# Flamingo layer pair with two expert stages on one core: the down bias in the first expert loop, a shorter merge, and expert choice in two groups of tiles

## The chip, the cores and the metric

The kernel runs on one core of one Trainium2 chip. The metric is the device time in microseconds of one execution, as the median of several runs. A core has TensorE (PE in the profile), VectorE (DVE), ScalarE (ACT), GpSimd (POOL) and the sync engine SyncE (SP), which here only issues DMA transfers. Each engine works through its own instruction stream in order; semaphores tie the streams together.

## The reference, cut to what matters

Sixteen sequences of 128 tokens with 256 features (2048 tokens) pass four stages. `g_x` and `g_f` are two learned gates each, `ctx` a second input of the same shape.

```python
x = x + tanh(g_x[0]) * long_conv_mix(layernorm(x), k, skip, ctx, ctx)        # FFT convolution, 8 heads
x = x + tanh(g_f[0]) * moe_top4(layernorm(x), gate, w_gate, w_up, w_down, b_gate, b_up, b_down)
x = x + tanh(g_x[1]) * attention(layernorm(x), memory=ctx, mask)             # one batch row at a time
x = x + tanh(g_f[1]) * moe_top8_threshold(layernorm(x), gate, gate_up, down)
```

The two expert stages have 32 experts each. The first takes the 4 best experts of a token by its router logits, weighs them with a softmax over the four, and adds the expert's down bias to its output:

```python
logits = x @ gate_w.T + gate_b
topk_logits, topk_idx = top_k(logits, 4)
w = softmax(topk_logits)
outs = ((up + 1) * gate * sigmoid(1.702 * gate)) @ w_down[e] + b_down[e]     # gate, up with biases, clipped
y = sum_k outs_k * w_k
```

The second takes the 8 best by softmax probability, keeps of these only as many as reach 0.8 of the sum of the eight (cumulative sum over the eight in order), renormalises, and has no biases.

## The kernel before, in words

Tokens lie as 16 tiles of 128 (`NT = 16`, P = 128, D = 256, NE = 32 experts). The stages follow each other, and the five engines' streams are written by hand, one function per engine (`@block.tensor` and so on). In each stream the calls come in the order `prepare(0)`, `experts(0)`, merge and attention, `prepare(1)`, `experts(1)`. `s` is the dictionary of a stage's semaphores; `wait(eng, sem, n)` is skipped where n is a constant of 0 or less. On VectorE `link(...)` makes an instruction raise a counter and the stream wait for it, so that the next one sees its result.

**Routing, `prepare(m)`.** For m = 0 TensorE transposes the normalised tiles in pairs (`all_transposes`, L937), ScalarE and VectorE in turn copy them out (L735, L1351), and TensorE multiplies with the router (`logits`, L957, lag of two pairs). VectorE does its four copies, then `parameters()` (L1207: a reduction of the mask, small constants, and 1 added to the up bias), then waits for all logits, adds the router bias (L1362), takes the eight highest of each of 16 tiles (MAX8, L1375), replaces them by a mark (L1397), compares (L1400, `mask_e`), and goes on to count rows per expert and to lay out a table of work tiles. After the logits TensorE runs seven warming products of ones (`keep_warm(7)`, L971), then waits for the mask and adds it up over partitions (L973), and later makes the tables (L981 to L995). GpSimd ranks the chosen experts (`ranks`, L545). For m = 1 the logits come from the attention stage, VectorE waits for all eight pairs of tiles (`s["l"]` = NQ = 8), subtracts the maximum, ScalarE takes the exponential (L743), and VectorE normalises, takes the maxima, forms cumulative sums in seven linked steps (L1387), cuts at the threshold and replaces. SP writes the normalised rows and the weights to a table in HBM (L337, L353).

Two fp32 biases `b_gate`, `b_up` are kept in `in_bp` as a rounded upper part (rows 0 to 31, ScalarE L739) and the rest (rows 32 to 63, VectorE L1467), in the type fp32r, which TensorE takes in one pass.

**Expert loop, `experts(m)`.** A work item v is two tiles of 128 rows, each of one expert; in this run the first loop has 40 items. A loop over steps runs all engines as a pipeline; in step v each does several items at different lags. Buffers and PSUM banks alternate by the parity of the item (`p`). GpSimd issues the gathers of item v-1 (L582, two) and the scatters of item v-6 (L595, two). VectorE does `mark(v)` (L1497), `index(v-1)` (L1506 to L1516), `first_half(v-4)` (L1525, L1528), `weigh(v-6)` (L1557: two instructions that multiply the outputs of down by the router weight and free the bank) and `second_half(v-4)`. TensorE does, in this order,

- `find_rows(v-1)`: row search for a gather (L1018), which waits for VectorE's index of the item before,
- `x_turn(v-3)`: transposes of the gathered rows (L1027),
- `gate_up(v-4)`: for each of two tiles a bias product, `sel` by `in_bp` (L1050), and the products with the weights (L1052),
- `h_turn(v-5)` (L1060),
- `down(v-6)` (L1074), which waits until `weigh` of the item two before it has freed its bank 6 or 7.

ScalarE does `x_turned(v-3)`, `sigmoid(v-4)`, `h_turned(v-5)` and `keep_weights(v-2)`, which also makes `sel`, the one-hot selection of an item's experts (L781). Before the first loop TensorE waits for the weights and for `s_bias` = 3 and then runs four warming products (L1104).

The first layer writes each row's four results to their own places in HBM (`y_table`). The down bias is not in the loop: after it TensorE turns the 2048 x 32 routing weights (L1114), ScalarE copies them out (L824), and in the merge TensorE multiplies them with the down biases pair by pair (`bias`, L1119, into bank 1).

**Merge and attention.** It runs over NQ = 8 pairs of tiles q, again as a pipeline with lags (`pairs(w, (do, lag), ...)`). SP loads the results of each pair (L365, 1 MB each) and, after the first and the fifth, half of `memory` (L369, 1 MB each), which lies behind the weights. GpSimd adds the four rows of results of a pair in three steps (`sum_rows`, L629) and turns variances into scales (`scales`, L637 to L640: `scales(1)` ahead of attention, `scales(2)` ahead of the second routing). Its order in iteration w is: two adds of pair w+1, `scales(1)` of w, `scales(2)` of w-2, third add of w+1; ahead of all it copies `home_rows` (L646). VectorE adds the bias product and the sum of rows into X and takes the moments (`add_rows`, L1591), adds the readout (L1621), and masks the scores (L1635). ScalarE normalises (L835), takes exponentials (L848) and copies turned tiles; TensorE turns, multiplies scores (L1141), turns the probabilities (L1149), reads out (L1157), turns for routing (L1166) and makes the second router's logits (L1175, all in bank 0), and last in its iteration the next pair's bias products (L1122). ScalarE's order is `turned_attn` (lag 2), first normalise (1), `turned_route` (3), `turned_x` (1), second normalise (2), exponential (1).

## Time and profile before

| | us |
|---|---|
| median of 3 runs | 775.7 (775.14 to 776.54) |
| profiled execution, its own time | 774.35 |
| its span, first to last instruction | 772.6 |
| mean granted TensorE clock | 0.921 |
| TensorE busy (share of span) | 608.2 (79%) |
| VectorE busy | 506.0 (65%) |
| GpSimd busy | 506.9 (66%) |
| ScalarE busy | 241.1 (31%) |

A row of the timeline is: start in us from the span's start, duration, engine, line of the kernel, operation, what it writes and reads, how many in a row; in brackets the idle time of the engine before it and what ended that. The granted clock is a share of full speed: 1.00 is 2.4 GHz, 0.50 is 1.2 GHz. Matmuls are pipelined, so that the records of neighbours overlap.

### The profile page before, as it was taken

How to read it: one execution, taken by the hardware profiler on the slowest of the kernel's cores; microseconds unless marked ns; L12 is line 12 of the kernel's file. 1: busy time of each engine (PE TensorE's matmuls, PEld its weight loads, DVE VectorE, ACT ScalarE, POOL GpSimd, SP SyncE). 2: the span in 40 equal slices, each digit the busy share in tenths (PEclk: the TensorE clock that was granted, in tenths of full speed). 3: DMA queues.
4: the chain of work that ended last, by engine and by line, in shares of the span. 5: the costliest groups of instructions: out<-in, count | busy, mean ns of one | idle time of the engine just before them, and what ended most of it. 6: DMA issues, size and time to landing. Idle time of an engine off the chain costs nothing.

```text
span 772.6 us, 13938 instructions
## 1 busy us (share of the span) xinstructions
PE 608.2 (79%) x3096; PEld 465.4 (60%) x3097; DVE 506.0 (65%) x1523; ACT 241.1 (31%) x785; POOL 506.9 (66%) x497
## 2 busy tenths in 40 slices
PE   4989999676877788787774776677999999999920
PEld 1444554643766666666652555534799888888820
DVE  5999998596777877878851566266556555555212
ACT  4441120140533334334321454302343333333200
POOL 5889996043677777777764986102468888888750
PEclk9999999898999999999986599568999999999985
DMA  8990003553232322222327933741244444444448
GB/s 280 398 382 0 1 10 154 152 147 79 76 103 76 96 74 82 82 83 90 96 84 297 401 138 126 243 112 38 63 76 77 79 81 80 72 78 74 74 45 326
DMA packets 49522, 96.98 MB, mean 126 GB/s; under 512 B 16964, under 2 KB 38085, under 8 KB 47184
## 3 DMA queue, kind: packets, MB, share of 16 engines
q1 hardware_dynamic: 30256, 62.35, 23.2%
q0 software_dynamic: 19200, 34.21, 20.1%
q8 instruction: 14, 0.23, 0.1%
q14 instruction: 20, 0.16, 0.1%
q10 hardware_dynamic: 32, 0.02, 0.0%
HBM read 71.65 MB, written 32.01 MB: 134 GB/s over the span
## 4 chain that ended last, share of the span: by engine, by line
DVE 25%; PE 19%; issue 19%; POOL 14%; DMA 13%; DVEq 5%; ACT 3%; SPq 1%; POOLq 0%; ACTq 0%
DMA acc<-X,idx_y 5%; PE bank L1043 4%; DVE scratch L1557 3%; DVEq L302 2%; POOL X L582 2%; DMA X<-table,idx_x 2%; POOL fold L514 2%; PE bank L1069 2%; POOL acc L598 2%; DVE xn L1508 2%; DVE found L1511 2%; POOL X L507 2%; PE bank L1052 2%; DVE vT L1535 1%; DMA wts<-y_table 1%
## 5 line engine op out<-in xcount | busy, mean ns | idle before, releaser
L598 POOL DMA_INDIRECT acc<-X,idx_y x60 | 95.5, 1592 | 25.1 <-issue 13.1
L582 POOL DMA_INDIRECT scratch<-table,idx_x x80 | 83.7, 1046 | 32.4 <-issue 22.1
L595 POOL DMA_INDIRECT y_table<-scratch,idx_y x80 | 80.6, 1008 | 28.0 <-issue 16.5
L902 PE MATMUL bank<-scratch,toep 128*128 128x512 f32 x192 | 88.7, 608 | 5.2 <-POOL scratch L498 2.5
L1043 PE MATMUL bank<-wts,scratch 128*128 x480 | 85.0, 330 | 2.2 <-issue 1.6
L1052 PE MATMUL bank<-wts,scratch 128*128 x320 | 81.9, 384 | 0.0
L582 POOL DMA_INDIRECT X<-table,idx_x x60 | 62.8, 1046 | 28.7 <-issue 14.9
L1043 PEld LDWEIGHTS bank<-wts,scratch 128*128 128x128 f32 x480 | 77.3, 190 | 7.0 <-issue 6.9
L902 PEld LDWEIGHTS bank<-scratch,toep 128*128 128x128 f32 x192 | 34.9, 193 | 48.3 <-issue 34.0
L1052 PEld LDWEIGHTS bank<-wts,scratch 128*128 128x128 f32 x320 | 55.9, 193 | 5.6
L1069 PE MATMUL bank<-wts,scratch 96*128 x240 | 56.7, 379 | 0.2 <-issue 0.2
L1018 PE MATMUL bank<-big,toep 128*128 x160 | 27.9, 297 | 28.3 <-DVE scratch L1516 18.3
L788 ACT ACTIVATE vT<-fold 128x256 f32<-128x256 f32 x40 | 16.7, 416 | 106.2 <-DVE fold L1525 106.2
L1557 DVE TENSOR_SCALAR X<-bank,X 128x256 f32<-128x256 f32 x60 | 26.3, 480 | 34.1 <-PE bank L1069 34.1
L1018 PEld LDWEIGHTS bank<-big,toep 128*128 128x128 f32 x160 | 21.2, 189 | 43.1 <-issue 43.0
L1069 PEld LDWEIGHTS bank<-wts,scratch 96*128 96x128 f32 x240 | 43.2, 190 | 5.2 <-issue 0.4
L776 ACT ACTIVATE X<-X (+1 forms) x120 | 24.6, 205 | 68.8 <-DMA X<-table,idx_x 67.1
L1497 DVE TENSOR_SCALAR toep<-iota_f,base,starts 16x128 f32<-16x128 f32 x80 | 26.5, 391 | 27.3 <-issue 27.3
L1074 PE MATMUL bank<-wts,mixed 128*128 x160 | 42.3, 389 | 0.0
L1298 DVE TENSOR_TENSOR prod<-bank,cols 128x512 f32<-128x512 f32 x64 | 40.9, 679 | 0.3 <-PE bank L902 0.3
L1013 PEld LDWEIGHTS bank<-big,scratch 128*128 128x128 f32 x240 | 32.1, 196 | 11.0 <-issue 9.8
L1013 PE MATMUL bank<-big,scratch 128*128 x240 | 33.2, 282 | 6.4 <-DVE scratch L1492 5.2
(258 smaller groups left out, 1353.5 us busy)
## 6 DMA issues: line engine op xcount, KB each, us to landing
wts<-in_experts SPq DMA_DIRECT2D x4, 3072.0 KB, 20.5
wts<-in_experts SPq DMA_DIRECT2D x4, 2560.0 KB, 9.4
wts<-y_table SPq DMA_DIRECT2D x8, 1024.0 KB, 13.0
table<-big SPq DMA_DIRECT2D x8, 512.0 KB, 3.1
cols<-in_ctx_cols SPq DMA_DIRECT2D x4, 512.0 KB, 8.4
big<-in_ctx_rows SPq DMA_DIRECT2D x4, 512.0 KB, 9.3
wts<-rev SPq DMA_DIRECT2D x4, 512.0 KB, 10.2
acc<-no_row SPq DMA_DIRECT2D x1, 2048.0 KB
```

Source lines behind the costliest of these rows:

```text
L582: g.indirect_dma_start(out=xt[:, p, t, :], out_offset=None, in_=table[m], in_offset=bass.IndirectOffsetOnAxis(ap=idx_x[:, p, t:t + 1], axi ...
L595: g.indirect_dma_start(out=y_table, out_offset=to, in_=y[:, p, t, :], in_offset=None, bounds_check=end, oob_is_err=False).then_inc(s[f"sc{ ...
L598: g.indirect_dma_start(out=acc[t], out_offset=to, in_=y[:, p, t, :], in_offset=None, bounds_check=end, oob_is_err=False, compute_op=ALU.add)\
L902: mm = t_.matmul(bank[n][:, :], toep[:, p, (lh - k) * P:(lh - k + 1) * P], kv[:, p, k, half * 512:(half + 1) * 512], start=(k == 0), stop= ...
L1013: mm = t_.matmul(bank[1][:, t * WT:(t + 1) * WT], marks_2[:, p, t, u, :], big[:, ds(e[n] * WT, WT)], start=(u == 0), stop=(u == 1))
L1018: mm = t_.matmul(bank[1][:, t * WT:(t + 1) * WT], marks[:, p, t, :], big[:, ds(e[t] * WT, WT)], start=True, stop=True)
L1043: mm = t_.matmul(bank[2 + p][:, t * 2 * P:t * 2 * P + 2 * I], xT_2[:, p, t * KB + k, u, :], wts[:, ds(e[n] * width + k * 2 * I, 2 * I)], s ...
L1052: mm = t_.matmul(dst, xT[:, p, (t * KB + k) * P:(t * KB + k + 1) * P], wts[:, ds(e[t] * width + k * 2 * I, 2 * I)], start=False, stop=(k = ...
L1069: mm = t_.matmul(bank[6 + p][:, t * D:(t + 1) * D], hT_2[0:I, p, t, u, :], wts[0:I, ds(e[n] * width + 4 * I, D)], start=(u == 0), stop=(u ...
L1074: mm = t_.matmul(bank[6 + p][:, t * D:(t + 1) * D], hT[0:I, p, t, :], wts[0:I, ds(e[t] * width + 4 * I, D)], start=True, stop=True)
L1298: v.tensor_tensor(prod[:, lh, half * 512:(half + 1) * 512].rearrange("p (n j) -> p n j", j=G), bank[n][:, :].rearrange("p (n j) -> p n j", ...
L1557: last = v.tensor_scalar(y[:, p, t, :], bank[6 + p][:, t * D:(t + 1) * D], wt_rows[:, ds(2 * v_ + t, 1)], None, ALU.mult)
```

## The change

- **Down bias.** It is loaded twice into `down_raw` and split like the input biases into `down_b` in fp32r (ScalarE copy after its last step of `prepare(0)`, VectorE subtraction after all of its `prepare(0)`, `s_bias` 4 and 5). `down_pair` is `down_b` with zeros beside it. A new TensorE function `down_bias(v-5)` comes first in each step: a product of 512 columns that opens the bank (bias for the first tile, zeros for the second) and one of 256 for the second tile. The wait for `weigh` moves from `down` to it, and `down` accumulates on top. `sel` is made by a ScalarE function of its own, `select(v-3)`, last in its step. TensorE waits for `s_bias` = 5 ahead of its warming products.
- **Merge.** The turning of the weights and the bias products are gone. GpSimd adds ranks 0, 1 and 2, 3 in one instruction of twice the width, VectorE adds both halves into X. In the iteration w = 0 GpSimd does `scales(1)` of pair 0 before it waits for pair 1, and copies `home_rows` after that. The first half of `memory` has a place of its own (`prod`) and is loaded ahead of the first expert loop, the second half after the fifth pair's results.
- **Routings.** In the first, VectorE does parts of `parameters()` between its copies and takes maxima and replacements of tiles 0 to 7 while the products of the others run. In the second it does tiles 0 to 11 (all steps) and then 12 to 15, whose logits lie in bank 1; ScalarE takes the first group's exponential ahead of its last `turned_route`.

```diff
@@ SP
                 if m == 0:
+                    for n in range(2):
+                        sp.dma_start(down_raw[n * NE:(n + 1) * NE, :], down_bias0).then_inc(s_par2, 16)
                     moved = x_moved.rearrange("(t i b) d -> b i t d", t=NT, i=G)
...
                 sp.wait_ge(N[m]["tab"], 2)
+                if m == 0:
+                    sp.wait_ge(s_bias, 5)
+                    sp.dma_start(memory[0], ctx_batch[0:NB // 2, :, :].rearrange("b s d -> s b d")).then_inc(s_mem[0], 16)
...
-                        if q % 4 == 0:
+                        if q == NQ // 2:
...
@@ GpSimd
-                pool.wait_ge(s["l"], 1)
+                pool.wait_ge(s["l"], 2)
...
+            def sum_rows(q, p):
+                two = y_rows[:, 2 * q:2 * q + 2, :, :]
+                pool.wait_ge(s_sums[q], 16)
+                g.tensor_tensor(two[:, :, 0:2, :], two[:, :, 0:2, :], two[:, :, 2:4, :], ALU.add).then_inc(C["hm"], 1)
...
-            pool.wait_ge(s_sums[0], 16)
-            g.tensor_copy(home_rows, home_f[:, :].unsqueeze(2).to_broadcast([P, NT, NE])).then_inc(C["hm"], 1)
             for w in range(-1, NQ + 2):
-                pairs(w, (sum_rows(2), -1), (sum_rows(1), -1), (scales(1), 0), (scales(2), 2), (sum_rows(0), -1))
+                if w == 0:
+                    scales(1)(0, 0)
+                    sum_rows(1, 1)
+                    g.tensor_copy(home_rows, home_f[:, :].unsqueeze(2).to_broadcast([P, NT, NE])).then_inc(C["home"], 1)
+                    continue
+                pairs(w, (sum_rows, -1), (scales(1), 0), (scales(2), 2))
@@ ScalarE
+                if m == 0:
+                    act.wait_ge(s_par2, 16 * 8)
+                    a.activation(down_b[0:2 * NE, :], down_raw, ACT.Copy).then_inc(s_bias, 1)
...
+                def select(v, p):
+
+                    e = experts_of(ACTIVATION, v)
+                    wait(act, s["db"], v - 1)
+                    for t in range(2):
+                        last = a.activation(sel[:, p, t, :], eye2[:, ds(e[t], 1)].to_broadcast([P, P]), ACT.Copy)
+                    last.then_inc(s["sel"], 1)
...
+                    if m == 0 and due(v, over, 3):
+                        select(v - 3, 1 - p)
...
             for w in range(NQ + 3):
+                if w == NQ + 2:
+                    act.wait_ge(N[1]["e0"], 1)
+                    a.activation(lg[:, 0:NT - 4, :], lg[:, 0:NT - 4, :], ACT.Exp).then_inc(N[1]["e1"], 1)
@@ TensorE
                 if m == 0:
-                    pe.wait_ge(s_bias, 3)
+                    pe.wait_ge(s_bias, 5)
...
                 def down(v, p, e):
                     pe.wait_ge(s["htc"], v + 1)
-                    wait(pe, s["y"], v - 1)
                     if m == 1:
+                        wait(pe, s["y"], v - 1)
...
-                                       wts[0:I, ds(e[t] * width + 4 * I, D)], start=True, stop=True)
+                                       wts[0:I, ds(e[t] * width + 4 * I, D)], start=False, stop=(t == 1))
...
+                def down_bias(v, p):
+
+                    wait(pe, s["y"], v - 1)
+                    t_.matmul(bank[6 + p][:, :], sel[:, p, 0, :], down_pair[:, :, :], start=True, stop=False)
+                    mm = t_.matmul(bank[6 + p][:, D:2 * D], sel[:, p, 1, :], down_b[:, :], start=False, stop=False)
+                    mm.then_inc(s["db"], 1)
...
+                    if m == 0 and due(v, over, 5):
+                        down_bias(v - 5, 1 - p)
                     if due(v, over, 1):
                         find_rows(v - 1, 1 - p, of(1))
...
-            def bias(q, p):
-                wait(pe, C["add"], q)
...
@@ VectorE
+                if m == 0:
+                    first, second = slice(0, NT // 2), slice(NT // 2, NT)
+                    turned(1)
+                    validity()
+                    turned(3)
+                    parameters()
+                    turned(5)
+                    v.memset(routed[:, :, NE:], NONE[m])
+                    biased(0)
+                    turned(7)
+                    link(v.memset(top[:, first, K:8], NONE[m]))
+                    take(first)
+                    biased(1)
+                    link(v.memset(top[:, second, K:8], NONE[m]))
+                    take(second)
                 else:
...
+                    v.memset(routed[:, :, NE:], NONE[m])
+                    for of in (slice(0, NT - 4), slice(NT - 4, NT)):
+                        probabilities(of)
+                        highest(of)
+                        keep_to_threshold(of)
+                        take(of)
...
             prepare(0)
+            dve.wait_ge(s_bias, 4)
+            v.tensor_tensor(down_b[NE:2 * NE, :], down_raw[NE:2 * NE, :], down_b[NE:2 * NE, :].bitcast(fp32),
+                            ALU.subtract).then_inc(s_bias, 1)
             experts(0)
...
-                link(v.tensor_tensor(two, two, bank[1][:, :], ALU.add))
-                dve.wait_ge(C["hm"], 3 * q + 4)
+                dve.wait_ge(C["hm"], q + 1)
                 by_two = two.rearrange("p (j d) -> p j d", j=2)
-                v.tensor_tensor(by_two, by_two, y_rows[:, 2 * q:2 * q + 2, 0, :], ALU.add).then_inc(C["add"], 1)
+                link(v.tensor_tensor(by_two, by_two, y_rows[:, 2 * q:2 * q + 2, 0, :], ALU.add))
+                v.tensor_tensor(by_two, by_two, y_rows[:, 2 * q:2 * q + 2, 1, :], ALU.add).then_inc(C["add"], 1)
```

`turned(n)` is the copy of pair n, `biased(n)` the bias add and the maxima of half n, `highest` the maxima, `take` the replacements, `keep_to_threshold` the sums and the cut, and `probabilities` the softmax of a group, all as they stood before but over the group's tiles.

## Rows read from the trace of the kernel before

**Rows 1.** Busy time by stretch: us, TensorE, its loads, VectorE, ScalarE, GpSimd, clock, DMA share, GB/s.

```profile
187.00:410.00 223.00, 178.47 (x990) 145.54 (x988) 167.51 (x550) 82.85 (x284) 164.35 (x160) 0.98 0.28 85
```

**Rows 2.** Groups by line, 200 to 385 us: count | busy, mean ns | idle before, releasers.

```profile
L595 POOL DMA_INDIRECT y_table<-scratch,idx_y x67 | 67.8, 1011 | 20.5 <-issue 13.8 <-DVE idx_x L1514 6.7
...
L1050 PE MATMUL bank<-in_bp,sel 128*128 128x256 f32 x70 | 29.4, 420 | 0.0
```

**Rows 3.** One line's instructions, first loop: ns least/median/most, first and last start.

```profile
L1557 DVE TENSOR_SCALAR scratch<-bank,scratch x80: 474/478/485, 204.9 to 404.6; 128x256 f32<-128x256 f32 x80
```

**Rows 4.** Timeline of VectorE in the first loop.

```profile
304.90 0.22 DVE L1516 TENSOR_SCALAR scratch<-found 128x2 f32 x1
...
384.88 0.88 DVE L1557 TENSOR_SCALAR scratch<-bank,scratch 128x256 f32<-128x256 f32 x2 [0.28 <-PE bank L1074]
```

**Rows 5.** Timeline of TensorE in the first loop, one step.

```profile
300.56 0.71 PE L1018 MATMUL bank<-big,toep 128*128 x4 [1.39 <-DVE scratch L1516]
...
303.72 1.03 PE L1074 MATMUL bank<-wts,mixed 128*128 x4
305.26 0.71 PE L1018 MATMUL bank<-big,toep 128*128 x4 [0.51 <-DVE scratch L1516]
```

**Rows 6.** Timelines of VectorE and TensorE in the first routing.

```profile
157.72 1.59 DVE L1375 MAX8 top<-scratch 128x8 f32<-128x32 f32 x16
...
162.37 0.69 DVE L1400 TENSOR_TENSOR skipv<-scratch 128x512 f32<-128x512 f32 x1
...
179.56 0.18 DVE L1480 COPY starts<-bank 16x32 f32<-16x32 f32 x1
...
154.75 6.17 PE L889 MATMUL bank<-ones 128*128 128x512 f32 x14
...
178.72 5.65 PE L889 MATMUL bank<-ones 128*128 128x512 f32 x8 [0.27 <-DVE in_bp L1467]
```

**Rows 7.** Timelines of ScalarE and VectorE in the second routing.

```profile
500.62 1.09 ACT L835 ACTIVATE big<-X,shift,rstd 128x256 f32<-128x256 f32 x2 [4.85 <-POOL shift L640]
...
512.21 1.54 DVE L1387 TENSOR_TENSOR tcum<-tcum 128x16 f32<-128x16 f32 x7
...
517.52 0.69 DVE L1400 TENSOR_TENSOR skipv<-scratch 128x512 f32<-128x512 f32 x1
```

**Rows 8.** Timelines of GpSimd, VectorE and ScalarE at the merge's start.

```profile
414.89 0.61 POOL L646 COPY wts<-home_f 128x512 f32<-128x512 f32 x1 [6.21 <-DMA wts<-y_table]
415.65 3.94 POOL L629 TENSOR_TENSOR wts<-wts 128x512 f32<-128x512 f32 x3 [0.15 <-POOL wts L646]
421.91 2.61 POOL L629 TENSOR_TENSOR wts<-wts 128x512 f32<-128x512 f32 x2 [2.33 <-DMA wts<-y_table]
...
419.69 0.69 DVE L1599 TENSOR_TENSOR X<-X,wts 128x512 f32<-128x512 f32 x1 [6.94 <-POOL wts L629]
...
422.55 0.69 DVE L1596 TENSOR_TENSOR X<-X,bank 128x512 f32<-128x512 f32 x1 [1.10 <-PE bank L1122]
...
426.31 1.09 ACT L835 ACTIVATE toep<-X,shift,rstd 128x256 f32<-128x256 f32 x2 [15.47 <-POOL shift L640]
```

**Rows 9.** Busy time by stretch, two pairs of the merge; columns as in rows 1.

```profile
451.50:459.40 7.90, 5.28 (x35) 4.21 (x35) 5.39 (x18) 4.32 (x12) 7.13 (x12) 0.99 0.86 332
...
485.30:494.90 9.60, 7.52 (x32) 6.74 (x31) 3.21 (x11) 4.22 (x11) 1.42 (x4) 0.50 0.83 276
```

**Rows 10.** The chain of waits in a step of the first loop: start, us.

```profile
207.73 0.12 PE bank L1050
...
208.93 0.88 PE bank L1074 x4
...
209.84 0.04 DVE scratch L1557
```

**Rows 11.** One line's instructions: GpSimd's adds in the merge, as in rows 3.

```profile
L629 POOL TENSOR_TENSOR wts<-wts x24: 1259/1265/1784, 415.6 to 473.3; 128x512 f32<-128x512 f32 x24
```

**Rows 12.** Timeline of TensorE in the merge, after its pause.

```profile
450.57 0.44 PE L1149 MATMUL bank<-ident,scratch 128*128 128x128 f32 x2 [2.62 <-ACT scratch L848]
```

More of the change, by code:

```diff
@@ L1156, in readout @@
                 for j in range(2):
[L1157 removed]
+                    mm = t_.matmul(bank[5 + p][:, j * D:(j + 1) * D], attnT[p][:, j, :], memory[2 * q // (NB // 2)][:, (2 * q + j) % (NB // 2), :],
                                    start=True, stop=True)
@@ L1174, in route @@
                     for k in range(KB):
-                        mm = t_.matmul(bank[0][:, b * NE:(b + 1) * NE], routT[p][:, k, j, :], rt[1][:, k * NE:(k + 1) * NE],
+                        mm = t_.matmul(bank[0 if b < NT - 4 else 1][:, b * NE:(b + 1) * NE], routT[p][:, k, j, :], rt[1][:, k * NE:(k + 1) * NE],
                                        start=(k == 0), stop=(k == KB - 1))
                 mm.then_inc(N[1]["l"], 1)
-            for w in range(-1, NQ + 3):
-                pairs(w, (turn_attn, 2), (turn_route, 3), (readout, 2), (turn_x, 1), (route, 3), (scores, 1), (bias, -1))
+            for w in range(NQ + 3):
+                pairs(w, (turn_attn, 2), (turn_route, 3), (readout, 2), (turn_x, 1), (route, 3), (scores, 1))
             prepare(1)
@@ new lines, in take, with turned, biased @@
+                def take(of):
+                    for t in range(of.start, of.stop):
+                        last = v.match_replace(taken[:, t, :], top[:, t, :], routed[:, t, :], GONE[m])
+                    link(last)
+                def turned(n):
+                    dve.wait_ge(s["tr"], n + 1)
+                    v.tensor_copy(xT_all[:, :, 2 * n * P:2 * (n + 1) * P],
+                                  bank[4 + n % 4][:, :].rearrange("p (k n) -> p k n", k=KB)).then_inc(s["xv"], 1)
+                def biased(n):
+                    dve.wait_ge(s["l"], n + 1)
+                    for c in range(2 * n, 2 * n + 2):
```

143 lines of the change are left out of this document (51 added, 92 removed).

## The prediction

> **What bounds the kernel now.** I read the busy time by stage first: first routing (131 to 187 us), first expert loop (to 410), merge and attention (to 505.5), second routing (to 540), second expert loop. In the first loop no engine is full by that view (TensorE 178 of 223 us, GpSimd 164) [rows 1], so it is waits and order that decide, and each stage has its own limit. The change touches all but the last.
>
> *First expert loop.* The groups by line [rows 2] give 67 scatter issues with 20.5 us of idle before them, 0.3 us each, put down to issue or to an index long ready: GpSimd never waits for another engine in steady state. Four issues per step (two gathers, two scatters) of about 1.02 + 0.3 us make 5.3 us, and the weigh instruction agrees: it ran 80 times, twice per item, the first at 204.9 [rows 3], and item 34 starts at 384.88 [rows 4], so 34 intervals of 5.29 us. TensorE needs less: a step runs from its first product at 300.56 to the end of the down product at 304.75 [rows 5], 4.19 us, and then it waits 0.51 us for VectorE's index before the next row search at 305.26. It has 1.1 us per step to spare on average.
>
> *Routings.* The last logits end where the warming products start, at 154.8 to 154.9; these last until 160.92. VectorE picks maxima from 157.72, replaces, and makes the mask from 162.37. Later TensorE starts four warming products at 178.72, once the bias pair is ready; they take 5.65 us, and the first row search stands behind them [rows 6]. In the second routing the last logits are there at 505.5, and the mask begins at 517.52, with seven linked cumulative sums (1.54 us) on the way [rows 7].
>
> *Merge.* Pair 0 has landed by 414.89; GpSimd copies, adds in three steps to 419.6, VectorE adds at 419.69 and its moments are ready at 421.45 (422.55 less 1.10 waited). But GpSimd has by then gone on to pair 1, waited for its transfer and added twice until 424.5, so the scales of pair 0 let ScalarE start only at 426.31 [rows 8]. From there a pair takes 7.9 to 9.6 us, with the granted clock at 0.99 in one and 0.50 in another [rows 9].
>
> **The change, part by part.**
>
> *1. First routing.* The reduction of the mask and the parameters, which stand between the last logits and the bias add (most of the 2.8 us to 157.72), move into VectorE's waits on transposes; half of the bias adds, maxima and replacements run before the last logits. Left after 154.9 is the second half: a tail of the first half's replacements 0.4, bias 0.4, eight maxima 0.8 (half of 1.59), fill and eight replacements 1.5 (half of the 3.06 from 159.31 to 162.37): mask at 158.1 instead of 162.37 [rows 6], 4.2 us earlier. The ones product that waits for it stands behind the warming products, which leaves 3.6 us of this to VectorE's chain. At the far end the bias pair for down is new: ScalarE's 64x256 copy is hidden behind VectorE, but VectorE's subtraction now comes after its last preparation step (ends 179.74), and the four warming products wait for it, not for the first bias pair: in the old clock they would start at 180.4, not 178.72, 1.7 us later [rows 6]. Net 3.6 - 1.7 = -1.9 us. Bounds: -3.6 (the 1.7 hidden) and -1.0. The two small loads go into SP's queue ahead of sixteen issues, whose copies are back well before the table write that SP sends next; half of the memory load moves ahead of the loop and collides with nothing longer than the first gathers: 0 each, at worst 0.5 together.
>
> *2. First expert loop.* Two products join each step: 512 and 256 columns on the reduced-precision path. The chain of waits prices a 256-column one at 0.12 us in the stream [rows 10], so the pair is 0.36; by its own record of 0.42 [rows 2] it would be up to 1.2. By work alone this fits into the 1.1 us spare and costs 0. What counts is the wait. The bias for item v-5 opens a bank that item v-7 held, so in step v it waits for the weighing of v-7; and v-7's down product was the last thing TensorE did in step v-1. Before, the wait stood with the down product, at the end of step v and for v-8, weighed long ago. Now it stands at the head, with the row search, transposes and gate product of four other items queued behind it. So TensorE and the weighing alternate: down ends 209.81, weighing starts 209.84 [rows 10]; it lasts 0.88 [rows 4]; VectorE to TensorE is 0.14 us (index ready 305.12, product 305.26 [rows 4, 5]), and I take 0.2, since here nothing is queued ahead. In sum a step is 4.19 + 0.36 + 0.03 + 0.88 + 0.2 = 5.66 us against 5.29. GpSimd (5.3) and VectorE (about 5.3) fit below it. 34 intervals x 0.37 = +12.6; the drain, whose steps are short, pays the handoff once or twice, +1; clock dips that lay in TensorE's spare now show, +1. Together +14 us. Bounds: +5 (5.45 per step: part of the pair hidden in the weight load, handoff at 0.14) and +24 (6.0: the pair at 0.7, between the two prices). ScalarE's selection moves to the end of its step with a second register load; the product needs it 1 us later than it is ready: 0.
>
> *3. Merge, start.* Turning the weights and the first bias products go; they lay beside the last scatters, 0. GpSimd's 3.94 us for three adds [rows 8] becomes one add of twice the width, at most 2 x 1.265 [rows 11]; the copy moves away. Moments of pair 0: 414.9 + 2.5 + two adds 1.4 + 1.0 = 419.8; scales come next in GpSimd's order, 1.7: ScalarE starts at 421.5 against 426.31, -4.8 us. Bounds -6 and -3.5.
>
> *4. Merge, cadence.* The loop's limit is not the sums but a circle: readout, add, moments (VectorE), scales (GpSimd), normalise and exponential (ScalarE), turn and readout (TensorE). Fewer adds don't shorten it. Two things lengthen it. The bias products end TensorE's burst in each pair; without them its pause, 2.62 us before a turn [rows 12], grows by a microsecond. The last pairs, which already have none, run at 0.50 and 9.6 us, the others at 7.9 when the clock is full [rows 9]. If three full pairs drop to about 8.9, +3. Bounds 0 and +7. The Trainium skill (TensorE: Matmul & The Clock Gate, "Loop structure matters more than you think") says that a loop nest which lets TensorE wait between products runs it cold. By that rule alone every pair would take the 9.6 us, +7. Second, both of VectorE's adds now read SBUF twice while GpSimd's double-width add runs. GpSimd's add stretches from 1.265 to 1.784 us in the record [rows 11], so something is shared; I take 0.3 us in six pairs, +2 (bounds 0 and +4). The Trainium skill (SBUF — State Buffer, "SBUF: two separate sides") makes it an exclusive lock for a whole instruction; by that alone an add could lose 2.5 us where it comes second.
>
> *5. Second routing.* Twelve tiles are chosen while the last two products run, but cannot go past the exponential, which stands behind ScalarE's last normalise at 500.62 [rows 7]: VectorE goes on at 502.3, needs 8.0, then 5.5 for four tiles (the seven sums and the links cost nearly as much as for sixteen). Mask at 515.8, -1.7; the ones product then follows a shorter pause at a higher clock, -0.8. Together -2.5; bounds -3 and -1.
>
> Sum: -1.9 + 14 - 4.8 + 5 - 2.5 = **+9.8 us**. The profiled execution took 774.35 (span 772.6), the median is 775.7, 0.2% above it: 784 to 785.5. I say 784.5.
>
> **The rivals.**
>
> *A, forecast, 0.6:* the loop is tied to the weighing at 5.55 to 5.85 us: 779 to 791.
>
> *B, other side, 0.2:* the wait at the head hides: VectorE reaches the weighing at once and the pair lies in weight loads and the sequencer's 1 us between steps, so the loop stays under about 5.4 us per step. For it: TensorE is idle there already. Against: the order 4.19 + 0.88 is 5.07 without bias or any handoff, 0.22 below the present period, and the pair alone is 0.36. Price: loop +0 to +4, rest -4 to -9: 768 to 774. It decides at 5.36 us per step (the other parts sum to -4.2, the drain and dips take 2, and 2.2 / 34 is 0.07), or at 5.5 if the merge's cadence stays as it is: below that the gains win.
>
> *C, 0.15:* the head wait is dearer (5.9 or more), since index, gather and gate product start late and VectorE in turn waits for the gate product before it weighs: loop +22, total 792 to 797.
>
> *D, 0.05:* the merge clock gives back all that its start gains and routing gains drown in the warming products, with the loop as in A: 788 to 793.
>
> **Numbers.** Likeliest 784.5. The range 770 to 793 takes in A, most of B and D, and the lower end of C. Two tenths of a per cent (1.6 us) is what a measurement can tell from no change: faster 0.19, same 0.06, slower 0.75.
>
> **What would show it.** Right: weigh instructions 5.65 us apart; TensorE's idle time in the loop put down to the weighing, ahead of the new bias product and not of the row search; GpSimd's gaps in the loop above 0.3 us. ScalarE's first normalise 6.6 us after the first pair has landed, not 11.4. The first mask 4 us sooner after the last logits, the row search only 2 us sooner; the second mask 10.3 us after its last logits instead of 12. Wrong: a loop still at 5.3 us with GpSimd gapless, or merge pairs of 7 us.

## The result and the profile after

The changed kernel takes **796.4 us** (median of 4 runs, 794.2 to 798.3) against 775.7 on the same chip: ratio 1.0265, interval 1.0237 to 1.0293. It is slower, as forecast, but by twice the forecast's +9.8, and outside its range. The profiled execution took 794.2 us, its span is 792.5, 19.9 longer than before. By the same marks in both traces (each is the start of the instruction, of the first one where a pair of tiles has several):

| stretch | before | after | difference | forecast |
|---|---|---|---|---|
| start to first row search | 184.21 | 182.06 | -2.15 | -1.9 |
| first row search to first weigh | 20.69 | 23.91 | +3.2 | 0 |
| first to last weigh | 199.35 | 214.62 | +15.3 | +14 |
| last weigh to first normalise | 22.06 | 16.94 | -5.1 | -4.8 |
| first normalise to last router product ("stretch of the merge") | 77.26 | 85.97 | +8.7 | +5 |
| last router product to mask | 13.95 | 12.94 | -1.0 | -1.7 |
| mask to end | 255.08 | 256.06 | +1.0 | -0.8 |

The forecast's -2.5 for the second routing is split as its text has it: 1.7 up to the mask, 0.8 at the ones product behind it. A profiled execution is one of several, and a stretch of the same code differs between them: mask to end takes 254.5 to 256.8 us in the other executions with this second loop, so that the +1.0 tells nothing.

**Loop.** The groups by line from 187 to 420 us (idle time and its releaser at the end of a row) answer to [rows 2]:

```profile
L595 POOL DMA_INDIRECT y_table<-scratch,idx_y x77 | 77.7, 1009 | 32.7 <-issue 19.0 <-DVE scratch L1581 9.1 <-DVE idx_x L1538 4.6
L1054 PE MATMUL bank<-in_bp,sel 128*128 128x256 f32 x80 | 33.2, 414 | 3.3 <-ACT sel L786 2.1 <-issue 1.2
L786 ACT ACTIVATE sel<-eye 128x128 fp32r x80 | 20.3, 300 | 18.3 <-issue 12.7 <-PE bank L1086 5.6
L1085 PE MATMUL bank<-down_pair,sel 128*128 128x512 f32 x40 | 20.1, 501 | 42.7 <-DVE scratch L1581 42.7
```

TensorE now stands 42.7 us, 1.07 us an item, for the weighing, ahead of the new bias product (L1085): the row that the prediction asked for. GpSimd's scatters wait for others too. A step on TensorE's timeline, beside [rows 5]:

```profile
303.34 0.50 PE L1085 MATMUL bank<-down_pair,sel 128*128 128x512 f32 x1 [1.09 <-DVE scratch L1581]
303.68 0.28 PE L1086 MATMUL bank<-down_pair,sel 128*128 128x256 f32 x1
303.80 0.61 PE L1022 MATMUL bank<-big,toep 128*128 x4
304.25 0.60 PE L1031 MATMUL bank<-ident,scratch 128*128 128x128 f32 x4
304.60 0.36 PE L1054 MATMUL bank<-in_bp,sel 128*128 128x256 f32 x1
...
306.86 1.03 PE L1078 MATMUL bank<-wts,mixed 128*128 x4
309.13 0.50 PE L1085 MATMUL bank<-down_pair,sel 128*128 128x512 f32 x1 [1.24 <-DVE scratch L1581]
...
310.38 0.36 PE L1054 MATMUL bank<-in_bp,sel 128*128 128x256 f32 x1
```

The weighing between the down product and the next pair is

```profile
308.20 0.87 DVE L1581 TENSOR_SCALAR scratch<-bank,scratch 128x256 f32<-128x256 f32 x2
```

The down product ends at 307.89, the weighing runs from 308.20 to 309.07, and the pair starts at 309.13, 0.46 us ahead of the row search. From the ninth weigh to the 35th a step is 5.69 us, where it was 5.26. What that view doesn't show is a second tie just below the first. ScalarE's row here is

```profile
309.75 0.51 ACT L786 ACTIVATE sel<-eye 128x128 fp32r x2 [0.51 <-PE bank L1086]
```

so the selection ends at 310.26, and the gate product that reads it starts at 310.38. (The bias pair at 309.13 is not what held it, though the row names it: this selection, the 22nd, needs only the 20th pair done, and that one ran from 303.34.) In the step before there was more room: a selection ready at 304.06 for a product at 304.60. While the loop fills, the selection is late and the first weigh with it:

```profile
193.11 0.36 PE L1054 MATMUL bank<-in_bp,sel 128*128 128x256 f32 x1 [0.79 <-ACT sel L786]
...
197.90 0.36 PE L1054 MATMUL bank<-in_bp,sel 128*128 128x256 f32 x1 [1.30 <-ACT sel L786]
...
202.62 0.36 PE L1054 MATMUL bank<-in_bp,sel 128*128 128x256 f32 x1 [1.03 <-issue]
```

**Merge.** GpSimd's first sum and scales, then VectorE, beside [rows 8]:

```profile
430.81 2.34 POOL L625 TENSOR_TENSOR wts<-wts 128x1024 f32<-128x1024 f32 x1 [6.20 <-DMA wts<-y_table]
435.84 0.24 POOL L632 TENSOR_SCALAR var_e<-mv 128x2 f32<-128x2 f32 x1 [2.69 <-DVE mv L1634]
...
437.46 2.34 POOL L625 TENSOR_TENSOR wts<-wts 128x1024 f32<-128x1024 f32 x1
439.75 0.61 POOL L644 COPY wts<-home_f 128x512 f32<-128x512 f32 x1
440.32 2.78 POOL L625 TENSOR_TENSOR wts<-wts 128x1024 f32<-128x1024 f32 x1
```

```profile
439.83 1.06 DVE L1624 TENSOR_TENSOR X<-X,wts 128x512 f32<-128x512 f32 x1 [4.09 <-POOL wts L625]
440.93 2.72 DVE L1625 TENSOR_TENSOR X<-X,wts 128x512 f32<-128x512 f32 x1
...
444.63 0.39 DVE L1661 SCALAR_TENSOR_TENSOR scratch<-mask_u,bank 128x256 f32<-128x256 uint8 x1
```

The first normalise comes at 437.53, 6.7 us after the first pair landed, not 11.4. But the first mask of scores comes 7.1 us behind it, where it was 5.1: VectorE waits for GpSimd's second sum, and its own second add, 0.69 us elsewhere, takes 2.72 beside GpSimd's third sum. Later even an instruction on 128x2 numbers is held:

```profile
453.61 2.34 POOL L625 TENSOR_TENSOR wts<-wts 128x1024 f32<-128x1024 f32 x1
```

```profile
454.45 1.53 DVE L1667 TENSOR_SCALAR smax<-smax 128x2 f32<-128x2 f32 x1
...
483.15 2.27 DVE L1667 TENSOR_SCALAR smax<-smax 128x2 f32<-128x2 f32 x1
```

The sum and the first of these end within 0.03 us of each other (455.95, 455.98), and so does the second with a sum from 483.06 to 485.40; the same VectorE instruction takes 0.17 us at 463.42, with no sum beside it. The read-outs of successive pairs are 10.29, 9.98, 9.18, 10.29, 8.94, 9.49 and 8.70 us apart, where they were 8.18, 7.74, 8.83, 8.18, 8.68, 8.95 and 9.59.

**Second routing.** VectorE goes on with twelve tiles only behind the exponential, and its seven sums cost nearly as much for four tiles (1.38 us) as for twelve (1.48):

```profile
522.09 0.55 DVE L1358 TENSOR_REDUCE row<-toep 128x12 f32<-128x384 f32 x1 [2.12 <-ACT toep L869]
...
525.83 1.48 DVE L1375 TENSOR_TENSOR tcum<-tcum 128x12 f32<-128x12 f32 x7
...
533.55 1.38 DVE L1375 TENSOR_TENSOR tcum<-tcum 128x4 f32<-128x4 f32 x7
```

### The profile page after: what moved, and what is told of

It reads as the page before. It is cut to its first block, busy times and chain, and to the rows that moved or that the text cites. A ratio compares the mean times of both kernels' runs of the same rounds, so it can differ in the third digit from the quotient of the medians.

```text
span 792.5 us, 13984 instructions
## 1 busy us (share of the span) xinstructions
PE 610.0 (77%) x3112; PEld 472.0 (60%) x3113; DVE 516.3 (65%) x1545; ACT 244.6 (31%) x783; POOL 497.2 (63%) x481
## 3 DMA queue, kind: packets, MB, share of 16 engines
q1 hardware_dynamic: 30304, 62.38, 22.6%
## 4 chain that ended last, share of the span: by engine, by line
PE 34%; DVE 19%; issue 16%; POOL 13%; DMA 11%; ACT 3%; DVEq 3%; SPq 0%; POOLq 0%; ACTq 0%
PE bank L1056 6%; PE bank L1047 5%; DMA acc<-X,idx_y 4%; PE bank L1078 3%; DVE scratch L1581 3%; DMA X<-table,idx_x 3%; PE bank L1073 2%; PE bank L1031 2%; POOL fold L514 2%; POOL X L582 2%; POOL acc L598 2%; PE bank L1156 2%; POOL X L507 2%; PE bank L1085 2%; PE bank L893 1%
## 5 line engine op out<-in xcount | busy, mean ns | idle before, releaser
L582 POOL DMA_INDIRECT scratch<-table,idx_x x80 | 85.0, 1062 | 42.7 <-DVE idx_x L1538 22.2
L595 POOL DMA_INDIRECT y_table<-scratch,idx_y x80 | 80.6, 1008 | 33.6 <-issue 19.9
L1073 PE MATMUL bank<-wts,scratch 96*128 x240 | 58.4, 388 | 0.4 <-issue 0.4
L1581 DVE TENSOR_SCALAR X<-bank,X 128x256 f32<-128x256 f32 x60 | 26.3, 479 | 40.9 <-PE bank L1073 40.9
L1085 PE MATMUL bank<-down_pair,sel 128*128 128x512 f32 x40 | 20.1, 501 | 42.7 <-DVE scratch L1581 42.7
L1085 PEld LDWEIGHTS bank<-down_pair,sel 128*128 128x128 f32 x40 | 7.5, 187 | 58.0 <-DVE scratch L1581 57.9
L1581 DVE TENSOR_SCALAR scratch<-bank,scratch 128x256 f32<-128x256 f32 x80 | 35.0, 479 | 7.6 <-PE bank L1078 7.6
```

The source lines that it names most:

```text
L582: g.indirect_dma_start(out=xt[:, p, t, :], out_offset=None, in_=table[m], in_offset=bass.IndirectOffsetOnAxis(ap=idx_x[:, p, t:t + 1], axi ...
L595: g.indirect_dma_start(out=y_table, out_offset=to, in_=y[:, p, t, :], in_offset=None, bounds_check=end, oob_is_err=False).then_inc(s[f"sc{ ...
L1073: mm = t_.matmul(bank[6 + p][:, t * D:(t + 1) * D], hT_2[0:I, p, t, u, :], wts[0:I, ds(e[n] * width + 4 * I, D)], start=(u == 0), stop=(u ...
L1085: t_.matmul(bank[6 + p][:, :], sel[:, p, 0, :], down_pair[:, :, :], start=True, stop=False)
L1581: last = v.tensor_scalar(y[:, p, t, :], bank[6 + p][:, t * D:(t + 1) * D], wt_rows[:, ds(2 * v_ + t, 1)], None, ALU.mult)
```

## The experiments

Ratios are to the kernel before, on the same chip. "Loop" is first to last weigh, "stretch" that of the merge, both from the profiled execution; "fill" is first row search to first weigh.

| kernel | median us | ratio [interval] | fill | loop | stretch |
|---|---|---|---|---|---|
| before | 775.7 | 1 | 20.7 | 199.4 | 77.3 |
| changed | 796.4 | 1.0265 [1.0237, 1.0293] | 23.9 | 214.6 | 86.0 |
| bias after gate | 800.1 | 1.0317 [1.0294, 1.0340] | 26.3 | 216.8 | 85.9 |
| select early | 790.7 | 1.0197 [1.0161, 1.0232] | 20.6 | 213.0 | 86.1 |
| both ("loop edits") | 779.5 | 1.0041 [1.0020, 1.0062] | 22.6 | 200.3 | 85.8 |
| before + head wait | 782.6 | 1.0100 [1.0078, 1.0123] | | 207.8 | 76.4 |
| loop edits + two adds | 776.6 | 1.0008 [0.9985, 1.0031] | | | 83.2 |
| loop edits + filler | 773.7 | 0.9993 [0.9964, 1.0021] | | | 82.8 |
| loop edits + both of these | 771.3 | 0.9954 [0.9940, 0.9968] | | | 80.9 |
| changed + wide filler | 791.9 | 1.0203 [1.0176, 1.0231] | | 214.6 | 83.0 |

Medians are of 4 to 10 executions, stretches of one. That limits the fill above all: the granted clock dips in it in some executions. With both loop edits it takes 22.6 us where the clock is 0.76 from 190 to 195 us, and 21.0 in the execution of "loop edits + two adds", whose loop is the same, at 1.00. Without a dip it is 20.7 before, 23.9 changed, 20.6 with the selection early and 21.0 with both edits.

### The loop

**Bias after gate.** In TensorE's `step`:

```diff
-                    if m == 0 and due(v, over, 5):
-                        down_bias(v - 5, 1 - p)
                     if due(v, over, 1):
                         find_rows(v - 1, 1 - p, of(1))
...
                         gate_up(v - 4, p, of(4))
+                    if m == 0 and due(v, over, 5):
+                        down_bias(v - 5, 1 - p)
```

> The changed kernel, with TensorE's down_bias moved from the head of the step to between gate_up and h_turn, where TensorE anyway waits for VectorE's hidden rows; the same products, the same count. Theory W (the wait at the head binds: TensorE stood 42.7 us in 40 groups behind weigh, and find_rows, x_turn and gate_up stood behind it): the loop goes back from 5.7 to about 5.3 us a step, 38 steps, so 780 to 785 us where the changed kernel has 796.4. Theory P (the products' own time binds, 0.4 us a step on a full TensorE): no gain, 795 to 798. Theory S (ScalarE's selection, which lands 0.1 us ahead of gate_up, is the next bound right behind): only part, 788 to 794, and gate_up then waits on ScalarE.

Measured: 800.1 us, 5.80 us a step. No theory had a loss. The wait for the weighing is gone from TensorE (L1085 idles 0.0), and what stands in its place is the selection:

```profile
306.56 0.60 PE L1031 MATMUL bank<-ident,scratch 128*128 128x128 f32 x4
308.12 0.36 PE L1054 MATMUL bank<-in_bp,sel 128*128 128x256 f32 x1 [0.97 <-ACT sel L786]
```

```profile
305.49 0.42 ACT L793 ACTIVATE vT<-fold 128x256 f32<-128x256 f32 x1 [2.50 <-DVE fold L1549]
305.81 0.37 ACT L804 ACTIVATE mixed<-bank 128x256 f32<-128x256 f32 x1
306.45 0.35 ACT L778 ACTIVATE scratch<-scratch  x2 [0.27 <-issue]
307.23 0.51 ACT L786 ACTIVATE sel<-eye 128x128 fp32r x2 [0.43 <-issue]
```

Gate product, VectorE's first half, sigmoid, `h_turned`, `keep_weights`, selection, gate product of the next item: a ring of one step, that is a closed chain of waits that leads from a step into the next, so that no step can be shorter than it. Before, the selection in step v was for item v-2; now it is for v-3, so the gate product of the very next step needs it, and a whole step of slack is gone. (No run puts the lag back to 2; what the runs move is the selection's place in the step.)

**Bias before gate**: the same pair behind `x_turn`, ahead of `gate_up`.

> The changed kernel, with down_bias moved behind find_rows and x_turn, ahead of gate_up: some 1.0 us of TensorE work now covers most of the 1.1 us wait, but products and wait still stand ahead of gate_up. Theory W: most of the wait is hidden, 5.3 to 5.4 us a step, 781 to 787 us. Theory P: no gain, 795 to 798. If gate_up's lateness (and not find_rows' or x_turn's) is what carried round the loop, then this gives much less than the kernel with the products behind gate_up: 790 to 796 against 780 to 785.

Measured: 797.8 us (1.0294 [1.0262, 1.0325]), 5.77 a step. The wait at the bias product falls from 42.7 to 6.3 us, and the gate product's, for the selection, rises from 3.3 to 13.6: the same exchange. The time is the one that theory P had, the products' own cost; the run with both edits speaks against P.

**Select early.** In ScalarE's `step`, and at the same lag:

```diff
                         x_turned(v - 3, 1 - p)
+                    if m == 0 and due(v, over, 3):
+                        select(v - 3, 1 - p)
                     if due(v, over, 4):
                         sigmoid(v - 4, p)
```

> The changed kernel, with ScalarE's select moved from the end of its step to right behind x_turned, ahead of sigmoid. Theory of the fill (while the loop fills, gate_up stands behind the selection, which stands behind sigmoid, which stands behind the previous gate_up): the first weigh comes 2 to 3 us earlier against the first row search, while the steady step stays near 5.7 us, as the wait for weigh binds there: 793 to 795 us. If the selection also sets the steady step, each of 38 steps gives 0.2 to 0.4 us back: 781 to 788. If sigmoid, now 0.5 us later, sits on the path gate_up, VectorE, sigmoid, VectorE, h_turn, weigh: slower, 798 to 810.

Measured: 790.7 us, as its first theory has it, with a bit more: the fill is back at 20.6 (-3.3), the step is 5.66.

**Both.**

> Both edits: down_bias behind gate_up, select right behind x_turned. If the two faults of the loop are separate: the sum of the two gains alone, 777 to 783 us. If the selection was the bound hidden behind the wait: more than the sum, the step at or under 5.3 us.

Measured: 779.5 us, 5.26 us a step, the step of the kernel before. One edit alone gives +3.7 and -5.7 us; together they give -16.9. The loop was held by two rings of nearly the same length, and opening one shows the other. The products themselves, 0.46 us in TensorE's stream, cost nothing in the step once neither ring binds.

**Before + head wait.** The kernel before, and only

```diff
+                    if m == 0 and due(v, over, 5):
+                        wait(pe, s["y"], v - 6)
                     if due(v, over, 1):
                         find_rows(v - 1, 1 - p, of(1))
```

> The kernel before, with nothing but TensorE's wait for the weighing of v-7 set at the head of the step of the first loop, ahead of find_rows, as down_bias has it; no bias products in the loop. Ring theory (weigh, head wait, find_rows, x_turn, gate_up, h_turn, down, weigh is a ring of one step, and without the 0.4 us of bias products it is 0.4 us shorter than 5.66): the step is 5.26 to 5.35 us, 775 to 779. Rival (a wait at the head costs its stall whatever stands behind it: 0.3 to 0.4 us a step): 5.6 us a step, 786 to 790.

Measured: 782.6 us and 5.53 a step, between the two theories and beyond the first's bounds. The wait alone is 0.27 of the 0.43 us per step. That leaves 0.16 for the pair, but the pair is not that cheap. From its head product to the end of down, TensorE takes 4.19 us here and 4.55 in the changed kernel: the pair adds 0.36. What is dearer here is the handoff: between the end of down and the head product stand 1.34 us on average, in the changed kernel 1.14 (ninth to 31st weigh). A row search that stands at the head starts 0.24 to 0.41 us behind the weighing's end, the pair 0.06. Why, these rows don't say.

```profile
304.46 0.88 DVE L1559 TENSOR_SCALAR scratch<-bank,scratch 128x256 f32<-128x256 f32 x2
```

```profile
303.28 1.03 PE L1074 MATMUL bank<-wts,mixed 128*128 x4
305.69 0.71 PE L1018 MATMUL bank<-big,toep 128*128 x4 [1.38 <-DVE scratch L1559]
...
311.16 0.71 PE L1018 MATMUL bank<-big,toep 128*128 x4 [1.28 <-DVE scratch L1559]
```

### The merge, on the kernel with both loop edits

**Two adds**: GpSimd's 128x1024 sum as two of 128x512.

> The kernel with both loop edits (779.5 us), and GpSimd's sum of a pair as two adds of 128x512 in place of one of 128x1024; the same additions. From the first normalise to the last router product that kernel takes 85.8 us, where the kernel before takes 77.3. Theory L (the one long add of 2.34 us holds VectorE's small instructions, which show 1.1 to 1.5 us in place of 0.16 while it runs, and two adds of 1.2 us hold them half as long): 2 to 4 us less in that stretch, 776 to 778 us. Theory K (the clock lost with the bias products is what made the stretch longer): no change, 779 to 781, the two adds costing 0.1 us each more on a GpSimd that has the time.

**Filler**: a product of `ones` with 128x256 of ones into bank 1, twice a pair, at the bias products' old place; nobody reads the result.

> The kernel with both loop edits, and in the merge two products of ones with 128x256 of ones a pair, at the place where the kernel before has its two bias products; nobody reads what they write. Theory K (the bias products held TensorE's granted clock up in the merge, 0.73 against 0.67 from 420 to 530 us): the clock comes back to 0.72 or more and the stretch from first normalise to last router product shortens from 85.8 by 3 to 7 us: 773 to 777 us. Theory L (GpSimd's longer adds): no gain, 779 to 781, whatever the clock does. If the fillers stand in the way of TensorE's own products: 780 to 783.

**Both of these.**

> The kernel with both loop edits, GpSimd's sum of a pair in two adds, and the two filler products a pair that nobody reads. Apart they took 2.5 and 2.9 us off the 85.8 us from first normalise to last router product. If lock length and clock are two costs: 80.4 us for the stretch and 771 to 773 us. If the pairs' cadence steps between a few levels (the intervals show 8.5, 9.0 and 10.29 again and again) and either edit alone already moves it down one: 82 to 83 us, no gain on the one of the two that has the filler, 773 to 776.

Measured: 776.6, 773.7 and 771.3 us for 779.5; stretch -2.5, -2.9, and -4.9 together (85.8 to 80.9), so the two costs add up, in the medians too (-2.9, -5.8, -8.2). 771.3 us is below the kernel before.

**Mask first**: in round 1, `mask_scores(0)` ahead of `add_rows(1)`.

> The kernel with both loop edits, and in round 1 of the merge alone VectorE masks the scores of pair 0 ahead of adding pair 1. There the mask of pair 0 stands ready scores by 428 us and comes at 430.0, as VectorE waits 4.1 us for GpSimd's second sum and then adds for 3.8 us. Theory O (VectorE's order costs the 2 us by which the mask comes later after the first normalise than before): mask of pair 0 at 428.1, the stretch 1 to 2 us shorter, 777.5 to 778.5 us. Against it: pair 1's add, normalise and turn come 1 us later, and the cadence is set by pair 1's chain: no gain, 779 to 780.5.

Measured: 778.8 us (1.0035 [1.0012, 1.0058]). The mask of pair 0 comes at 5.1 us after the normalise, the 2 us are back, and the stretch is 86.6, not shorter. Its rival's guess, that the cadence hangs on the next pair's chain, fits; no run tests it by itself.

**Three adds**: rows summed on GpSimd as before the change, one add on VectorE, with the filler.

> The kernel with both loop edits and the filler, with the four rows of a token summed as before the change: GpSimd in three adds of 128x512, each behind the last, VectorE in one add. If the new division of the sum (one 2.34 us add on GpSimd, two reads of SBUF by VectorE) is what is left of the longer stretch: the stretch falls from 82.8 to 77 to 79 us, while the first normalise comes 0.5 to 1.5 us later (3.8 in place of 2.34 on GpSimd, 0.7 to 1.1 less on VectorE): 769 to 772 us. If the division is not the cause: the stretch stays at 82 to 84 us and the whole at 774 to 776.

Measured: 775.3 us (0.9986 [0.9963, 1.0010]), stretch 83.5. The new division of the sum is not what is left.

**Bias products cut to 8 columns**, in the kernel before; the bias is left out of the other columns.

> The kernel before, with the two bias products of a pair in the merge cut to 8 columns in place of 256, so that they take next to no time; the bias is left out of the rest of the columns, which are summed from what the bank held. Waits, adds and queues are those of the kernel before. Theory K (the products held the clock): the granted clock from 420 to 510 us falls from 0.71 towards 0.65 and the stretch from first normalise to last router product grows from 77.3 by 2.5 to 5 us: 777.5 to 781 us. If the clock is no cost in the kernel before, as other things set its cadence: 774 to 776.5. If the products stood in the way of others: 771 to 774.

Measured: stretch 83.6, **+6.4 us**, above the expectation; the first row is this run, the second the kernel with filler and two adds:

```profile
428.90:514.40 85.50, 59.29 (x265) 52.69 (x265) 44.91 (x129) 36.56 (x89) 46.96 (x79) 0.60 0.56 205
```

```profile
420.90:503.70 82.80, 52.86 (x265) 42.89 (x266) 51.78 (x151) 36.65 (x90) 43.91 (x75) 0.79 0.60 219
```

(Stretch, TensorE, its loads, VectorE, ScalarE, GpSimd, then the granted clock, 0.60 and 0.79 of 2.4 GHz.) The run's total of 791.8 us can't be compared: with columns of the bias missing, other experts are chosen, and the second expert loop is longer.

**Changed + wide filler**: nothing but two 128x512 products of ones a pair.

> The changed kernel with nothing but the two filler products of 128x512 a pair in the merge, which nobody reads. Theory K (of the 8.6 us that the merge's stretch grew by, the clock is the greater part, as the kernel before loses 6.4 us when its bias products are cut): the stretch goes from 86.0 to 78 to 81 us and the whole from 796.4 to 788 to 791 us. If GpSimd's one long add is the greater part: 83 to 85 us, 793 to 795.

Measured: 791.9 us, stretch 83.0 at a clock of 0.74 for 0.66. The clock is that of the kernel before (0.74), and of the +8.7 only 3.0 are back: less than theory K had (5 to 8), and the most that its rival had.

**One group** in the second routing.

> The kernel with both loop edits, but the second routing chooses its experts in one group of 16 tiles, behind the last router products, as the kernel before does. From last router product to mask the two groups take 12.9 us and the kernel before 13.95. If two groups are worth what the traces say: 1.0 us slower, 780 to 781 us. If they only moved VectorE's work into the merge, where it delays the last pairs: no change or faster, 778.5 to 779.8. By the forecast's term of 2.5 us: 782.

Measured: 778.1 us (1.0028 [1.0007, 1.0049]). Last router product to mask takes 13.88 us for 12.93: the two groups are worth 0.95 us there. In the whole no difference shows.

### Towards a faster kernel

ScalarE's order in a round is second normalise of q-1, then exponentials of q. In the kernel with filler and two adds:

```profile
445.25 1.09 ACT L837 ACTIVATE big<-X,shift,rstd 128x256 f32<-128x256 f32 x2 [4.06 <-POOL shift L636]
446.25 0.38 ACT L850 ACTIVATE scratch<-scratch,smax 128x128 f32<-128x128 f32 x1
```

```diff
-                pairs(w, (turned_attn, 2), (first, 1), (turned_route, 3), (turned_x, 1), (second, 2), (exponent, 1))
+                pairs(w, (turned_attn, 2), (first, 1), (turned_route, 3), (turned_x, 1), (exponent, 1), (second, 2))
```

> The kernel of the two adds and the filler, and in ScalarE's round of the merge the exponentials of a pair ahead of the second normalise of the pair before. Ring theory of the merge (exponential, turn, read-out, VectorE's sum and statistics, GpSimd's scale, second normalise, next exponential: ScalarE stands 2.3 and 4.2 us for GpSimd's scale while the masked scores of the next pair are there 2 us before): each of 7 intervals gives 0.5 to 2 us, stretch 70 to 77 us, 762 to 769 us in all. Rival (the normalise, then later, only delays the router's turn and product, and what the exponentials gain the last pair loses): 770 to 775.

Measured: 769.1 us (0.9915 [0.9888, 0.9941]), at the edge of the ring theory's time, but the stretch is 79.8 where the theory had 70 to 77: 1.1 us less, while the clock fell from 0.79 to 0.67. The same edit alone on the kernel before:

> The kernel before, with nothing but ScalarE's order in the merge: the exponentials of a pair ahead of the second normalise of the pair before. In the changed kernel with its loop edits, two adds and filler this edit took the stretch from 80.9 to 79.8 us. If the ring through GpSimd's scale and the second normalise binds the kernel before as well: stretch 74 to 76.5 us, 771 to 774. If it bound only where GpSimd's wider adds made the scales late: 774.5 to 776.5. If the router's turn, then later, comes to the end: 776 to 779.

Measured: 769.3 us (0.9925 [0.9889, 0.9962]), stretch 73.6, both a little below the theory's bounds: the order binds the old kernel too. Now with fillers of 128x512 on the best version, then four of them, then, on the kernel before with exponentials first and none of the change, each bias product three times:

> The kernel with both loop edits, two adds, and the exponentials ahead of the second normalise (769.1 us, stretch from first normalise to last router product 79.8 us), with its two filler products a pair of 128x512 in place of 128x256. If the granted clock still costs something in the merge: it rises from the 0.85 or less of that stretch and the stretch falls to 77 to 79 us, 766 to 768.5 us. If the fillers, twice as long, now stand ahead of the turns: 80 to 82 us for the stretch, 769 to 771.

> The kernel of 762.1 us (both loop edits, two adds, exponentials first, two filler products of 128x512 a pair) with four of them a pair. The stretch of the merge there is 71.5 us at a clock of 0.83. If more activity still buys clock: 68 to 71 us, 757 to 761. If two already buy what there is and four stand in the way of the turns: 72 to 76 us, 762 to 767.

> The kernel before with the exponentials first (769.3 us, stretch 73.6 us, clock 0.76), and each bias product of the merge issued three times in a row into the same place, so that the result stays. None of the change is in it. Theory K (the clock of the merge follows what TensorE is given there): clock 0.83 or more, stretch 68 to 71 us, 763 to 767 us. If the longer products delay VectorE's first add of each pair: 769 to 773.

Measured: **762.1 us** (0.9819 [0.9780, 0.9858]), stretch 71.5 at a clock of 0.85; 763.7 (0.9858 [0.9836, 0.9881]), stretch 72.5; 768.5 (0.9916 [0.9896, 0.9936]), stretch 70.8 at 0.92. The first gains 7.0 us where its theory had 3 at most. The last lies between its theories: stretch and clock are theory K's, but in the whole it does not differ from the 769.3 us of the same kernel with single bias products. The best, of 762.1 us, beats both kernels: it is the change with both loop edits, two adds, exponentials first and the long filler.

```profile
421.00:494.40 73.40, 53.52 (x267) 37.97 (x266) 46.71 (x151) 36.30 (x90) 45.66 (x75) 0.85 0.68 248
```

## Why the prediction was wrong

- **First routing, right.** -2.15 for -1.9; the warming products wait for `down_pair` as told.
- **Loop, the head wait: right in mechanism and size.** 5.69 us a step for 5.66, +15.3 for +14. The terms hold too: TensorE's part is 4.55 (4.19 + 0.36), and the wait is 1.14 for 1.11, though split otherwise: the weighing starts 0.21 us behind the end of down and not 0.03 (in every other step VectorE is still at other work), and the pair starts 0.06 behind the weighing and not 0.2. With the row search at the head the wait would be 1.34. Rival B fell, since the wait binds; rival C's time holds the result, its mechanism (5.9 us a step) does not.
- **Loop, the selection: the step that failed.** "ScalarE's selection moves to the end of its step with a second register load; the product needs it 1 us later than it is ready: 0." I compared times in a trace of before and missed that the lag went from 2 to 3. It cost 3.3 us in the fill (select early gave them back) and formed a second ring about as long as the first, so that the loop would have stayed slow without the head wait (5.80 us a step with the bias behind the gate product).
- **Merge, start, right.** -5.1 for -4.8.
- **Merge, cadence: too small.** +8.7 for +5, inside the bounds of its two parts (0 to 11). Here the term was mis-sized. Both mechanisms are real: the filler gives back 2.9 to 3.0, two short adds 2.5. With both, the stretch is still 3.6 us above the kernel before, at a higher clock (0.79 for 0.74), and the cause of that stays open; neither the order of the first mask nor the division of the sum is it, and no run undid the move of the `memory` loads. The shares are not fixed either: taking the bias products out of the kernel before costs 6.4, which with the 2.5 would be the whole +8.7. And with exponentials first and the longest extra products in both kernels, the stretches are 71.5 and 70.8, only 0.7 apart. The two cited rules of the Trainium skill come out so. TensorE: Matmul & The Clock Gate ("Loop structure matters more than you think"): this case agrees, the clock of the kernel before falls from 0.74 to 0.60 and the stretch grows by 6.4 us when its bias products are cut short. SBUF — State Buffer ("SBUF: two separate sides"): the trace agrees that it is a lock and no sharing, a VectorE instruction of 0.17 us lasts 1.53 or 2.27 and ends with GpSimd's sum. I had gone below both rules for the likeliest value.
- **Second routing: too large.** The mask came 1.0 us sooner, not 1.7. VectorE went on 1.5 us behind the start of the last normalise as told, but the last four tiles took 6.1 us up to the mask, not 5.5. The ones product still ran at half clock (2.08 us) after a pause of 4.17, so its 0.8 did not come.
- **Second loop: +1.0**, unforecast, and within what the same code differs by from one execution to another.

Of the 10.1 us between +9.8 and +19.9, the loop with its fill is 4.5, the cadence 3.7, the second routing with its ones product 1.5, the second loop 1.0, and the two gains come to -0.6.

## What to carry to other kernels

When a change moves a producer by one step of a software pipeline, count for each consumer how many steps of slack are left before comparing times in the old trace; a ring of one step at the period of the loop shows hardly any idle time until another is opened. Undo suspects in pairs as well as alone: here each alone gave -5.7 and +3.7, and both -16.9 us. Before removing products as useless work, ask what clock the rest of that stage will run at.

## What the runs showed of the hardware

- Products that nobody reads made a stage faster: on the best version, two of 128x512 a pair in place of two of 128x256 took its stretch from 79.8 to 71.5 us and its median from 769.1 to 762.1; four gave nothing more. In the kernel before with exponentials first, tripled bias products raised the stretch's clock from 0.77 to 0.92 and left the whole time where it was (768.5 for 769.3).
- The clock is not all: with the exponentials first, the stretch was 79.8 us at a granted clock of 0.67, against 80.9 at 0.79 without that edit.
- VectorE instructions on 128x2 numbers, 0.17 us long, took up to 2.27 us beside one GpSimd add (483.15), and a 0.69 us add took 2.72; the other way round, GpSimd's pair of 128x1 instructions took 1.53 us in place of 0.50 (463.44) beside VectorE's adds at 463.49 and 464.21.
- A product that waited for VectorE's weighing at the head of TensorE's step started 0.06 us behind its end where it was the bias pair, and 0.24 to 0.41 us behind it where it was the row search.
